# A two-layer graph kernel: adjacency columns in another order, row writes from GpSimd, and x2's altered rows by an indexed DMA through a zeroed tensor

### What does this kernel compute?

```python
def layer0(x, adj, pairs, Wq, bq, Wk, bk):          # cut
    q = (x[sub] @ Wq.T + bq).reshape(-1, 8, 64)
    k = (x[obj] @ Wk.T + bk).reshape(-1, 8, 64)
    att = (q * k).sum(-1) / sqrt(64)
    scores = zeros((8, n, n)); scores[:, sub, obj] = att.T
    scores = where(adj == 0, -inf, scores); scores[:, di, di] = 1e-7
    return softmax(scores, 2).sum(0) / 8 @ x
def layer1(x, adj, W, b):
    return relu((adj @ x) @ W.T + b)
x = layernorm(x + layer0(x, ...))
x = layernorm(x + layer1(x, ...))
```

### Which lines change?

Six things. (1) Of tiles 0 and 1, the right-hand columns are loaded behind tile 6 into a buffer of their own and cast by VectorE; the sums of `adj` go in another order. (2) The small pair tables wait until the last adjacency tile has landed. (3) The `zrows` writes are issued by GpSimd; SyncE issues the eight broadcasts of `low_bits` one behind the other, and `hits` waits for all. (4) The filter steps stand 4 steps earlier. (5) `difference`, `copy_r` and their fp16 operands go: a DRAM tensor `fixes` of 1408 + 128 rows is written with zeros once `slot_ok` is up, an indexed DMA writes the 64 rows of `delta` into it, all its row tiles are loaded back, and GpSimd adds them to x2. (6) Output tile 3 is multiplied inside the closing loop, which has two places without an `out_tile` and not three.

```diff
-CLOSE_UP = (3, 5, 7)
-FILTER_AT = [12 + (3 * j) // 2 for j in range(UN)]
-SUMS_AT = 51
+CLOSE_UP = (3, 5)
+FILTER_AT = [8 + (3 * j) // 2 for j in range(UN)]
+SUMS_AT = 47
...
+SUM_ORDER = (3, 4, 5, 6, 7, 8, 0, 1, 9, 10)
...
                 tile(k, 0, N, adj_in[k % STAGES])
-                if k == 2:
-                    tile(1, G1 * P, N, adj_in[1])
-                    tile(0, G1 * P, N, adj_in[0])
                 if k == 6:
+                    for t in range(2):
+                        sp.dma_start(rest[t], adjT[t * P:(t + 1) * P, G1 * P:N]).then_inc(adj_first_in[2 * t], 16)
                     sp.dma_start(pc_i, pairs_c).then_inc(pairs_c_in, 16)
+            sp.wait_ge(adj_in[(KT - 1) % STAGES], adj_count(KT - 1))
             sp.dma_start(pair_i[:, :], pairs.rearrange("(p c) t -> p (c t)", p=FP)).then_inc(pairs_in, 16)
...
-            for i in range(KT):
-                sp.wait_ge(zrow_ok, i + 1)
-                for r0, r1 in pieces(i):
-                    sp.dma_start(zrows[i * P + r0:i * P + r1, 0:ZDEG], z[r0:r1, i % ZB, 0:ZDEG]).then_inc(zrow_out[i % ZB], 16)
-                if i < 2:
-                    objects(2 + i)
-                elif i < 6:
-                    subjects(i - 2)
...
+            sp.wait_ge(slot_ok, 1)
+            sp.dma_start(fixes[0:KT * P, :].rearrange("(p t) (h n) -> p (t h) n", p=P, n=D // 2),
+                         across[:, :, :].rearrange("p t s -> p (t s)")[:, None, 0:D // 2]
+                         .to_broadcast([P, 2 * KT, D // 2])).then_inc(fixes_zero, 16)
+            sp.wait_ge(fixes_out, 16)
+            for i in range(KT):
+                done, _ = r_in(i)
+                for r0, r1 in pieces(i):
+                    sp.dma_start(r_sb[i][r0:r1, :], fixes[i * P + r0:i * P + r1, :]).then_inc(done, 16)
...
+                if i < KT:
+                    pool.wait_ge(zrow_ok, i + 1)
+                    for r0, r1 in pieces(i):
+                        g.dma_start(zrows[i * P + r0:i * P + r1, 0:ZDEG], z[r0:r1, i % ZB, 0:ZDEG]).then_inc(zrow_out[i % ZB], 16)
...
+            pool.wait_ge(target_ok, 1)
+            pool.wait_ge(fixes_zero, 16)
+            pool.wait_ge(delta_ok, 1)
+            g.indirect_dma_start(fixes, bass.IndirectOffsetOnAxis(target_i[0:HALF, 0:1], 0),
+                                 delta[0:HALF, :], None).then_inc(fixes_out, 16)
...
-                pool.wait_ge(r_copied, i + 1)
-                g.tensor_tensor(x2[0:r, i, :], x2[0:r, i, :], r_sb[0:r, i % 3, :], ALU.add).then_inc(x2_fixed, 1)
+                done, count = r_in(i)
+                pool.wait_ge(done, count + 16 * len(pieces(i)))
+                g.tensor_tensor(x2[0:r, i, :], x2[0:r, i, :], r_sb[i][0:r, :], ALU.add).then_inc(x2_fixed, 1)
...
+            dve.wait_ge(fixes_zero, 16)
             link(v.tensor_copy(across[:, :, :], psum[:, 2, 0:384].rearrange("p (t s) -> p t s", s=P)))
...
-            def difference(i):
-
-                if i < KT:
-                    m = krows(i)
-                    if i >= 2:
-                        pe.wait_ge(r_copied, i - 1)
-                    mm(psum[0:m, R_BANK[i], :], oh16[:, i * P:i * P + m], d16, start=True, stop=True).then_inc(r_ps, 1)
...
-            difference(0)
             out_tile(2)
-            out_tile(3)
             pe.wait_ge(v_ok, 2)
             pe.wait_ge(v16_ok, 1)
             pe.wait_ge(ac_ok, 1)
-            tile = 4
+            tile = 3
```

More of the change, by code:

```diff
@@ L545, in fast_path @@
 def fast_path(nc, block, sems, flag, x, adj, adjT, diag, pairs, pairs_c, wqT, bq, wkT, bk, wT, b, bits, const32, const16,
-              zrows, low_bits, out):
+              zrows, low_bits, fixes, out):
     ctx = ExitStack()
@@ L580, in fast_path @@
         z = sb("z", [P, ZB, ZW])
+        rest = [square[:, t * (N - G1 * P):(t + 1) * (N - G1 * P)] for t in range(2)]
         again = [x_agg[:, KT * D // 2 + k * N:KT * D // 2 + (k + 1) * N] for k in range(2)]
@@ L646, in fast_path @@
         used32 = sb("used32", [P, 1])
+        target, spare = sd[:, 0:1], sd[:, 1:2]
+        target_i = sb("target_i", [P, 1], I32)
         xsxo = sb("xsxo", [P, 2 * D])
@@ L686, in fast_path @@
         xoc = scratch[0:HALF, 2560:2560 + D]
-        d16 = at(scratch, 3072, D // 2).bitcast(F16)
         v16 = at(scratch, 3328, D // 2).bitcast(F16)
-        r_sb = at(scratch, 3584, 3, D)
+        r_sb = ([scratch[:, n * D:(n + 1) * D] for n in range(6)]
+                + [scratch[:, 3584 + n * D:3584 + (n + 1) * D] for n in range(4)] + [xsxo[:, 0:D]])
         delta = tx[:, 0, :]
-        hi_tmp = tx[:, 1, :].bitcast(F16).rearrange("p (a n) -> p a n", n=D)
+        hi_tmp = tx[:, 1, 0:D // 2].bitcast(F16)
         dT16 = square[:, 512:1024].bitcast(F16).rearrange("p (h t n) -> p h t n", h=2, n=P)
@@ L710, in fast_path @@
         last16 = c16[0:1, N + 2 * P + FP + HALF:C16]
-        oh16 = iota16
         pairs_in = sem("pairs_in")
@@ L777, in fast_path @@
         ac_ok = sem("ac_ok")
-        oh_ok = sem("oh_ok")
+        target_ok = sem("target_ok")
         qk_ok = sem("qk_ok")
@@ L785, in fast_path @@
         delta_ok = sem("delta_ok")
-        d16_ok = sem("d16_ok")
         dT_lo = sem("dT_lo")
@@ L813, in fast_path @@
         y_ps = sem("y_ps")
-        r_ps = sem("r_ps")
+        fixes_zero = sem("fixes_zero")
         const_in = sem("const_in")
@@ L817, in fast_path @@
         zrow_out = [sem(f"zrow_out{s}") for s in range(ZB)]
-        r_copied = sem("r_copied")
+        fixes_out = sem("fixes_out")
         bias_ok = sem("bias_ok")
@@ L826, in fast_path, with r_in, adj_total @@
         Y_BANK = [A_BANK[i % 6] for i in range(KT)]
-        R_BANK = [2 + i % 2 for i in range(KT)]
         PARTS = [(0, D // 2), (D // 2, D)]
         PART_BANK = [A_BANK[(KT - 1 + n) % 6] for n in range(2)]
+        def r_in(i):
+            if i < XIN:
+                return x_in[i], x_count(max(range(i, KT, XIN)))
+            if i < XIN + STAGES:
+                return adj_in[i - XIN], adj_total(i - XIN)
+            return adj_first_in[i - XIN - STAGES], 16 if i == XIN + STAGES + 1 else 32
+        def adj_total(n):
+            return adj_count(max(range(n, KT, STAGES))) + arrived(k for k in REREAD if REREAD[k] == n)
         def x_count(k):
@@ L835, in adj_count @@
         def adj_count(k):
-            return arrived(range(k % STAGES, k + 1, STAGES))
+            return arrived(range(k % STAGES if k % STAGES >= 2 else k % STAGES + STAGES, k + 1, STAGES))
         def again_count(k):
             mine = [t for t in REREAD if REREAD[t] == REREAD[k]]
-            return arrived(range(REREAD[k], KT, STAGES)) + arrived(mine[:mine.index(k) + 1])
+            return adj_count(max(range(REREAD[k], KT, STAGES))) + arrived(mine[:mine.index(k) + 1])
         @block.sync
@@ L862, in _ @@
                     sp.wait_ge(a16_act, 2)
-                    sp.wait_ge(a16_ok, 3)
-                if k == 5:
-                    sp.wait_ge(a16_act, 3)
+                if 5 <= k <= 6:
+                    sp.wait_ge(a16_ok, k - 4)
                 if k >= 7:
-                    sp.wait_ge(a16_act, k - 3)
+                    sp.wait_ge(a16_act, k - 4)
                 if k - STAGES in SEEN_FIRST:
@@ L889, in subjects @@
                 if n == 0:
-                    sp.wait_ge(a16_act, KT)
+                    sp.wait_ge(a16_act, KT - 1)
                     sp.wait_ge(adj_same, len(SEEN_FIRST))
@@ L893, in subjects @@
                 e0, e1 = OBJECTS[n]
-                sp.dma_start(sub_low[:, e0:e1], low_bits[0:1, e0:e1].to_broadcast([P, e1 - e0])).then_inc(low_in[n], 16)
-            objects(0)
-            objects(1)
+                sp.dma_start(sub_low[:, e0:e1], low_bits[0:1, e0:e1].to_broadcast([P, e1 - e0])).then_inc(pairs_c_in, 16)
+            for n in range(len(OBJECTS)):
+                objects(n)
+            for n in range(len(OBJECTS)):
+                subjects(n)
             sp.wait_ge(coef_ok, 1)
@@ L957, in link @@
                 did.wait(pool)
[L959 to L962, removed]
+            for i in range(KT + 1):
+                if i < KT:
+                    pool.wait_ge(zrow_ok, i + 1)
+                    for r0, r1 in pieces(i):
+                        g.dma_start(zrows[i * P + r0:i * P + r1, 0:ZDEG], z[r0:r1, i % ZB, 0:ZDEG]).then_inc(zrow_out[i % ZB], 16)
+                if i >= 1:
+                    r = krows(i - 1)
+                    pool.wait_ge(x2_hi, i)
+                    g.tensor_tensor(x216[0:r, 1, i - 1, :], x2[0:r, i - 1, :], x216[0:r, 0, i - 1, :],
+                                    ALU.subtract).then_inc(x2_lo, 1)
             pool.wait_ge(pairs_in, 32)
@@ L1049, in _ @@
             high_x(2)
-            act.wait_ge(adj_in[1], adj_count(1))
-            cast(1, G1 * P, N)
             for k in range(3, KT):
@@ L1056, in _ @@
             act.wait_ge(adj_in[1], adj_count(9))
+            act.wait_ge(a16_ok, 4)
             check_adj(9, adj32[1], 0)
@@ L1152, in edge_v @@
                 act.wait_ge(dw_ps, 1)
```

(63 more changed lines are left out.)

### Where does the old version spend its time?

How to read it: one execution, slowest core, us unless ns; L and a number is a source line. 1 busy time by engine, 2 the same in 40 slices (tenths; PEclk the granted TensorE clock), 3 DMA queues, 4 the chain that set the end, 5 groups by cost and what they waited for, 6 DMA issues and landing times.

```text
span 180.8 us, 2713 instructions
## 1 busy us (share of the span) xinstructions
PE 166.5 (92%) x940; PEld 83.9 (46%) x940; DVE 122.4 (68%) x323; ACT 97.5 (54%) x161; POOL 50.8 (28%) x59
## 2 busy tenths in 40 slices
PE   7896899799999988999999999999999999999950
PEld 2342344344544534455655444696545344444540
DVE  2359888559848998887994659222888513499991
ACT  5325684844944759999982371103232153358851
POOL 0000000000633456882387207000000022546620
PEclk9999999999999999999999999999999999999997
DMA  5999999575999627994799104600000000033343
GB/s 152 342 402 341 380 403 258 144 237 104 216 406 372 232 98 168 405 324 129 222 346 281 44 4 120 209 1 4 0 0 2 0 0 4 0 116 116 116 170 106
DMA packets 14245, 31.53 MB, mean 174 GB/s; under 512 B 4119, under 2 KB 4575, under 8 KB 14228
## 3 DMA queue, kind: packets, MB, share of 16 engines
q1 hardware_dynamic: 13588, 29.83, 49.7%
q0 software_dynamic: 640, 1.49, 3.0%
HBM read 25.70 MB, written 5.61 MB: 173 GB/s over the span
## 4 chain that ended last, share of the span: by engine, by line
PE 51%; DVE 23%; DMA 16%; ACT 3%; issue 3%; SPq 2%; DVEq 0%
PE f_psum L1651 24%; DMA f_stage<-in_adjT 12%; PE f_psum L1779 10%; DVE f_st L1344 6%; DMA zrows<-f_z 4%; PE f_psum L1747 4%; DVE f_z L1370 3%; PE f_psum L1588 3%; DVE f_z L1560 3%; PE f_psum L1685 3%; PE f_psum L1677 2%; DVE f_scratch L1300 2%; PE f_psum L1806 1%; ACT f_a L1032 1%; DVE f_z L1346 1%
## 5 line engine op out<-in xcount | busy, mean ns | idle before, releaser
L1588 PE MATMUL f_psum<-f_x_agg,f_a 128*128 128x512 f16 (+3 forms) x242 | 53.7, 380 | 4.0 <-ACT f_a L1032 3.3
L1651 PE MATMUL f_psum<-f_a,f_x 128*128 128x512 f16 (+3 forms) x264 | 56.0, 354 | 0.0
L1588 PEld LDWEIGHTS f_psum<-f_x_agg,f_a 128*128 128x128 f16 (+3 forms) x242 | 23.4, 99 | 33.6 <-ACT f_a L1032 5.7
L1651 PEld LDWEIGHTS f_psum<-f_a,f_x 128*128 128x128 f16 (+1 forms) x264 | 25.1, 97 | 20.9 <-issue 0.9
L962 POOL TENSOR_TENSOR f_x<-f_x 128x512 f16<-128x512 f32 (+1 forms) x11 | 12.7, 1157 | 58.3 <-ACT f_x L1076 58.3
L1779 PE MATMUL f_psum<-f_w,f_x_agg 128*128 128x512 f16 x120 | 27.4, 379 | 0.0
L1011 POOL TENSOR_TENSOR f_x<-f_x,f_scratch 128x512 f32<-128x512 f32 (+1 forms) x11 | 13.9, 1268 | 45.6 <-ACT f_scratch L1171 45.6
L1032 ACT ACTIVATE f_a<-f_stage 128x1354 f16<-128x1354 f32 (+3 forms) x11 | 12.4, 1126 | 11.2 <-DMA f_stage<-in_adjT 11.2
L1779 PEld LDWEIGHTS f_psum<-f_w,f_x_agg 128*128 128x128 f16 x120 | 11.7, 98 | 13.7
L1305 DVE SCALAR_TENSOR_TENSOR f_scratch<-f_stage,f_c,f_psum 128x400 f16<-128x400 f16 x25 | 14.8, 629 | 2.5 <-PE f_psum L1677 2.5
L1344 DVE BATCH_NORM_STATS2 f_st<-f_z 128x6 f32<-128x512 f32 (+1 forms) x21 | 14.6, 694 | 0.7
(11 more groups left out here) (244 smaller groups left out, 213.6 us busy)
## 6 DMA issues: line engine op xcount, KB each, us to landing
f_stage<-in_adjT SPq DMA_DIRECT2D x8, 677.0 KB, 7.9
f_x_agg<-in_adjT SPq DMA_DIRECT2D x4, 677.0 KB, 5.8
zrows<-f_z SPq DMA_DIRECT2D x10, 257.5 KB, 3.8
f_x<-in_x SPq DMA_DIRECT2D x10, 256.0 KB, 7.3
out<-f_stage SPq DMA_DIRECT2D x10, 256.0 KB, 2.0
f_scratch<-low_bits SPq DMA_DIRECT2D x3, 600.0 KB, 5.4
f_stage<-low_bits SPq DMA_DIRECT2D x3, 600.0 KB, 7.7
f_shared<-in_wT SPq DMA_DIRECT2D x1, 1024.0 KB, 6.2
```

The source lines that it names most:

```text
L1588: last = mm(psum[0:m, L0_BANK[i], :], a16[0:r, k, i * P:i * P + m], x16[0:r, h, k, :], start=(k == 0 and h == 0), stop=(k == KT - 1 and h ...
L1651: last = mm(psum[:, A_BANK[n % 6], 0:w], x216[0:r, h, k, t * P:(t + 1) * P], a16[0:r, k, c0:c0 + w], start=(k == 0 and h == 0), stop=(k == ...
```

### How long did it take before?

| what | before |
|---|---|
| time, median of 3 (lowest to highest) | 182.59 us (180.43 to 182.65) |
| the profiled execution: its time; its span | 182.73 us; 180.8 us |
| TensorE matmul busy | 166.5 us (92%) |
| VectorE busy | 122.4 us (68%) |
| ScalarE busy | 97.5 us (54%) |
| GpSimd busy | 50.8 us (28%) |
| granted TensorE clock, mean | 0.995 |
| DMA, best slices of 4.5 us | 402 to 406 GB/s |
| chain that ended last | PE 51%, DVE 23%, DMA 16%, ACT 3% |

### Faster or slower?

Slower: a run takes 11.7% more time than it did.

The changed kernel takes 203.69 us (median of 4 runs, 202.22 to 205.48) against 182.62 us for the kernel before (median of 4, 180.43 to 183.48): a ratio of 1.117, 95% interval 1.101 to 1.134. It is 21 us slower; 180.3 us was forecast. The profiled execution took 202.22 us, with a span of 200.4 us and a mean granted clock of 0.912 (before: 182.73, 180.8 and 0.995).

A forecast was written before the change was run, and what follows sets the result against it. TensorE was taken as the bound, busy 166.5 us of a 180.8 us span. Sum: 182.6 - 2 (front) - 1 (hash waits) - 3.3 (end) + 4 (stall) = 180.3 us, range 176.5 to 185.

The forecast's parts named there:

- The step that failed: At the 64 matmuls waiting for the zero fill: TensorE stalls 2 to 6 us, 4 taken as cost.
- The other way that the prediction named: Zero fill in 1 KB pieces takes 14 us under the gathers, nothing gained at front: 187 us; slower by over 2%: 0.14.
- a share: In the zero fill's landing time: an unsized allowance for 1.5 MB of gathers, beside 7.2 us transfer and about 2 latency.
- The middle: With the filter steps earlier, TensorE gains 1 us of its 1.3 us of hash waits.
- 7.4 us at 49 us: VectorE's wait there vanishes as row writes leave the broadcasts' queue; TensorE has its own work there.
- The end: First closing matmul starts 2.8 us earlier, VectorE ends 3.3 us earlier; reloads and GpSimd's adds should keep ahead of VectorE.
- The 2 us forecast for the front: Adjacency tiles 3 to 10 land earlier, taking back 2 us of TensorE's 3.3 us wait for ScalarE's casts.

### Why was the prediction wrong?

**The main cause.** The new DRAM tensor is zeroed by a 2.9 MB transfer that starts just when the slot rows are gathered. TensorE then waits, once for the gathers and once for the buffer that VectorE may not overwrite before the fill has landed, and the wait costs it its clock. The kernel before, with this fill and its wait alone added, went from 182.13 to 198.7 us; the changed kernel with the fill issued 37 us earlier went from 203.69 to 186.43 us. So 17 of the 21 us are this one transfer at this one place. Of the rest, the slots come 4.7 us later, and the end gives 2.9 us back.

**The step that failed: the stall was priced as a stall only.** The forecast said that TensorE would stall 2 to 6 us, took 4, and had no term for the clock. TensorE waited 7.9 us, 5.3 for the gathered rows and 2.6 for `rowm`, which VectorE makes from the buffer that the fill held. The granted clock fell to 0.50 in the first of these waits and stayed there for more than 20 us: the 64 fp32 matmuls behind `rowm` took 13.9 us and not 7.25, and the matmuls ahead of them and behind them lost 1.4 and 1.6 us. So the clock cost 9.6 us by the rows, and 7.9 + 9.6 is the 17 us of the main cause. With 46 unneeded matmuls in the stall the clock stayed at 1.00, those 64 took 7.25 us and the kernel 196.88 us (one run), although the fill was as late as ever. These are 6.8 us less, with the unneeded matmuls themselves reaching 0.9 us past the stall. The other way that the prediction named, a fill of 14 us and 187 us in all, had no term for the clock either. The Trainium skill, page "TensorE: Matmul & The Clock Gate", section "What's actually happening", says that the default state is throttled and activity releases it. The trace agrees with the fall (1.00 to 0.50 in a wait of 5.3 us); the release was slow in coming here, as the clock stood at 0.50 through 17 us of work without a gap.

**Why the stall was twice the size.** The fill was priced at 400 GB/s with "a share" for the gathers, to land 10 to 14 us after its issue. It took 17.2 us: together with the gathers 4.4 MB went, at 307 GB/s in the 13 us of full DMA, with about 1 us ahead and 3 us of thin traffic at its end. Even away from the gathers, issued at 74.7 us behind a read of 0.7 MB, it took 12.3 us. And the gathers were not in the sum as victims: the first two took 9.3 us to land, 3.7 before, and TensorE waited 5.3 us for them. With the explicit wait removed and the fill left in place the kernel still took 201.0 us (one run). The Trainium skill, page "DMA: Bandwidth & Descriptors", section "Queues, rings and completion order", says that each DMA engine goes round-robin between the queues it has work for; the slower gathers agree with that.

**The middle was forecast 1 us faster and came out slower.** The 1.3 us of hash waits did go, but a longer wait came ahead of them. The prediction took 7.4 us at 49 us for a wait of VectorE that would vanish; that is the length of one row write's transfer, and VectorE's waits for row writes came to 1.5 us in all. In the changed kernel it waits 3.3 us for a row write: GpSimd's row writes, beneath eight broadcasts issued at once, land in 6.5 us (median; 3.8 before), so VectorE gets its z buffers back late. It forms the last z at 66.7 us, 65.4 before, although the front had ended 2 us earlier in this execution; TensorE, early at the filter step, waits 4.7 us and again loses its clock, at 0.50 from 66.5 to 76.3 us. With the earlier front counted in, the slots still come 4.7 us later. On top of the early fill, giving the row writes and the order of broadcasts back to SyncE left a wait of 1.9 us, a clock of 0.995 over the profiled span, and 182.93 us, the time of the kernel before (183.48 us). Which of the two did it is open, as both were given back at once.

**What was right.** The end. From the end of `delta` to the first closing matmul it takes 9.0 us and not 11.8, the 2.8 us of the forecast, and to the last z of the last tile 32.5 us and not 35.4, 2.9 us against a forecast of 3.3; the reloads and GpSimd's adds stayed ahead of VectorE as forecast.

**What stays open.** The 2 us forecast for the front aren't shown. The degree sums, which close TensorE's first part, start at 36.0 us and not 38.0 in the changed kernel. But in the kernel before with only the fill added, whose front is the old one, they start at 36.9 us, and in the five variants of the changed kernel at 36.0 to 37.3. So the start moves by 1 us with the same front, and on average over these traces the gain is 0.7 us, less than that. With both costs taken away (early fill, row writes by SyncE) the end's gain is still there, but the matmul that spreads the slots comes at 109.8 us, 107.7 before: the last z comes only 0.4 us earlier, and TensorE waits 1.7 us for the looked-up candidates. Their eight gathers took 6.9 us to land (median; 5.8 before), and in 98 to 102 us the DMA moved 257 GB/s, 115 before, so it may be that the early fill pushed other reads into them. That part was read from the traces, not tested.

### What carries over to other kernels?

Price a new wait of TensorE in two terms: the wait, and the work behind it at half speed if the clock falls. Here the waits were 7.9 us and the lost clock 9.6 us, so the second term was larger than the first. Before a bulk transfer is put somewhere, list the small latency-bound transfers in flight at that time; they are hit even where no semaphore ties them to it, and a transfer whose data is known early (zeros) should go out in a quiet stretch. See then what its new place pushes back. When one engine reaches a step earlier, look at who hands it its input there: an early arrival becomes a longer wait, and here a lost clock.

### What did the runs show of the hardware?

- The clock did not come back soon with work that fills the timeline: in the changed kernel it stood at 0.50 from 124.7 to 147.5 us, of which TensorE was without a gap from 130.2 us on, mostly in 64-column fp32 matmuls. After the earlier wait of 4.7 us it was at 0.50 for 9.8 us, in which the profile shows TensorE busy 8.6 us. What it needs to rise was not isolated.
- Waits of 1.9, 1.7 and 1.1 us (row writes by SyncE, early fill) cost no clock in the profiled execution: 0.995 over the span (the three other runs of that kernel had 0.977 to 0.982, with no timeline to say where). Waits of 4.6 to 5.6 us were each followed by matmuls at half clock.
